# Products of the unit matrix with itself at three places in TensorE's program of a two-layer transformer-like kernel

## The edit

At three places TensorE multiplies the unit matrix by itself, 128x128 in float32, into a bank of PSUM whose content is not wanted: 12 times at the head of `values(0)`, 10 times at the head of `values(9)`, and 11 times ahead of `turn_maxima(0, 0)`. The results are overwritten. The wait for `pT_ready` moves ahead of the third place. Nothing else is altered.

```diff
+AWAKE = {0: 12, EARLY: 10}
+AWAKE_LAST = 11
...
+            def keep_awake(o, n):
+
+                for _ in range(n):
+                    pe.matmul(o[:, 0:P], ident[:, :], ident[:, :], start=True, stop=True)
+
...
             def values(i):
                 o = d_fill(attention_fill["values", i])
+                if i in AWAKE:
+                    keep_awake(o, AWAKE[i])
                 last = None
                 for b in range(0, i + 1, 4):
                     k = turn_probs(i, b)
...
+            pe.wait_ge(pT_ready, NT)
+            keep_awake(bank(2), AWAKE_LAST)
             turn_maxima(0, 0)
-            pe.wait_ge(pT_ready, NT)
             pe.wait_ge(mx_read, MU)
```

## The program it belongs to

```python
# layer 0, mixer: causal attention over all 2048 tokens
attn = jnp.einsum('bqk,bsk->bqs', Q, K) * scale
attn = jax.nn.softmax(jnp.where(causal[None, :, :], attn, -jnp.inf), axis=-1)
Z = jnp.einsum('bqs,bso->bqo', attn, V)
...
# layer 0, gate: a mixture of 8 experts, one for each token (argmax)
h = jax.nn.relu(xf @ W1[e] + b1[e])
out = out + m * (h @ W2[e] + b2[e])
...
# layer 1, mixer: attention within chunks of 64 tokens, 16 heads, plus a cross term
# layer 1, gate: four-head attention of all tokens over shared keys, then 9 experts
scores = jnp.einsum('bhsd,btd->bhst', Q, Kc) * scale
attn = jax.nn.softmax(scores, axis=-1)
out = jnp.einsum('bhst,btd->bhsd', attn, Vc)
```

## Baseline

| | |
|---|---|
| time, median of 3 runs | 684.98 us (683.83 to 686.69) |
| profiled execution, its own time | 686.1 us |
| its span in the profile | 684.0 us |
| mean granted TensorE clock | 0.96 of full |
| TensorE (matmul) busy | 616.4 us, 90% |
| VectorE busy | 483.8 us, 71% |
| ScalarE busy | 353.6 us, 52% |
| GpSimd busy | 356.1 us, 52% |
| chain of waits that ended last | TensorE 72%, VectorE 14%, "issue" 4%, ScalarE 4% |

### One profiled run, no edit

One profiled execution on the slowest core, in us unless ns is written; L12 is line 12 of the kernel. 1 busy time (PEld: TensorE's weight loads), 2 busy tenths in 40 slices (PEclk: granted clock), 3 DMA queues, 4 the chain that ended last, 5 costly groups with the idle time before them and its releaser, 6 DMA issues.

```text
span 684.0 us, 12559 instructions
## 1 busy us (share of the span) xinstructions
PE 616.4 (90%) x4496; PEld 411.5 (60%) x4497; DVE 483.8 (71%) x1140; ACT 353.6 (52%) x714; POOL 356.1 (52%) x369
## 2 busy tenths in 40 slices
PE   4874989975998999987899999999999999999996
PEld 2553679954765455645555555455545553688885
DVE  5763434541896677768877779888888884788996
ACT  2632355531585355543476677676666656433231
POOL 6517200046353641461478887888777778623311
PEclk9987899998999699999899999999999999999999
DMA  9701002211000000000000000000000000000101
GB/s 297 305 9 54 16 17 62 72 44 38 2 0 1 2 2 1 3 2 2 1 1 0 1 1 1 1 1 0 1 1 1 0 1 1 1 1 0 32 1 32
DMA packets 16616, 17.33 MB, mean 25 GB/s; under 512 B 1712, under 2 KB 15024, under 8 KB 16176
## 3 DMA queue, kind: packets, MB, share of 16 engines
q1 hardware_dynamic: 15536, 14.49, 6.4%
q0 software_dynamic: 1024, 2.10, 1.0%
HBM read 11.34 MB, written 5.24 MB: 24 GB/s over the span
## 4 chain that ended last, share of the span: by engine, by line
PE 72%; DVE 14%; issue 4%; ACT 4%; another core or an unknown queue 2%; DMA 2%; POOL 1%; SPq 0%; DVEq 0%; ACTq 0%
PE ps L2033 12%; PE ps L2023 9%; PE ps L2013 8%; PE ps L1757 5%; PE ps L2161 4%; DVE region L1078 4%; PE ps L1740 3%; PE ps L1844 3%; PE ps L2151 2%; PE ps L2153 2%; PE ps L2152 2%; PE ps L1926 2%; PE ps L1834 2%; DMA region<-slots_in 1%
## 5 line engine op out<-in xcount | busy, mean ns | idle before, releaser
L1078 DVE TENSOR_REDUCE region<-ps 128x1 f32<-128x512 f32 x256 | 160.7, 683 | 38.6 <-PE ps L2013 38.1
L1530 ACT ACTIVATE region<-ps 128x512 f32<-128x512 f32 x256 | 138.2, 600 | 58.7 <-PE ps L2023 58.7
L761 POOL TENSOR_TENSOR region<-region 128x512 f32<-128x512 f32 x80 | 109.1, 1366 | 42.3 <-ACT region L1530 38.6
L2023 PE MATMUL ps<-qmr,kr 98*128 98x512 f32 x256 | 111.9, 441 | 2.6 <-ACT region L1530 1.8
L2013 PE MATMUL ps<-kr,qmr 96*128 96x512 f32 x256 | 102.8, 411 | 2.0 <-DVE region L1078 1.6
L2033 PE MATMUL ps<-region 128*32 128x512 f32 x512 | 93.1, 608 | 0.0
L2040 PE MATMUL ps<-region,ones 128*32 128x512 f32 x192 | 92.9, 606 | 0.2 <-DVE region L1095 0.2
L766 POOL TENSOR_TENSOR region<-region 128x512 f32<-128x512 f32 x64 | 82.1, 1282 | 11.8 <-ACT region L1530 7.9
L2023 PEld LDWEIGHTS ps<-qmr,kr 98*128 98x128 f32 x256 | 48.7, 191 | 54.2 <-issue 28.4
L1757 PE MATMUL ps<-region 128*128 128x128 f32 x272 | 41.0, 300 | 21.7 <-issue 11.6
L2013 PEld LDWEIGHTS ps<-kr,qmr 96*128 96x128 f32 x256 | 49.0, 193 | 15.7 <-DVE region L1078 9.1
(11 more groups left out here) (283 smaller groups left out, 1235.7 us busy)
## 6 DMA issues: line engine op xcount, KB each, us to landing
region<-in_w SPq DMA_DIRECT2D x2, 2048.0 KB, 12.6
slots_in<-zeros SPq DMA_DIRECT2D x1, 1536.0 KB, 9.0
region<-slots_in SPq DMA_DIRECT2D x6, 256.0 KB, 2.9
slots_out<-og SPq DMA_DIRECT2D x6, 256.0 KB, 2.4
e<-in_e SPq DMA_DIRECT2D x1, 1152.0 KB, 15.5
x<-in_x SPq DMA_DIRECT2D x4, 256.0 KB, 3.7
out<-y SPq DMA_DIRECT2D x3, 256.0 KB, 2.3
e<-in_e SPq DMA_DIRECT2D x1, 576.0 KB, 16.4
```

Of the source, the lines that this page charges most:

```text
L761: ins = pool.tensor_tensor(o, held(tiles[0]), held(tiles[1]), ALU.add)
L1078: dve.tensor_reduce(mxp[:, u // HM, u % HM:u % HM + 1], bank(b), AX.X, ALU.max).then_inc(mx_read, 1)
L1530: act.activation(pm[:, t // 2, t % 2 * HM * P:(t % 2 + 1) * HM * P], bank(SCORE_BANKS[n % 3]), ACT.Exp, scale=SCM).then_inc(p_whole, 1)
L2023: pe.matmul(bank(SCORE_BANKS[n % 3]), kr[0:M_ROWS, t * P:(t + 1) * P], qr[0:M_ROWS, parity, :], start=True, stop=True).then_inc(st_filled, 1)
```

## A guess before measuring

Where the change acts, three stages were taken to run below TensorE's full clock after a pause. The terms 0.5 - 0.5 - 1.0 = -1 us gave 684.0 us against 684.98, range 681.3 to 688.5.

## Timing with the edit

New time over old: 1.0126, so slower.

The changed kernel takes 694.21 us (median of 10 runs, 691.05 to 698.0), the kernel before in the same measurements 685.35 us (median of 10, 682.76 to 689.07). The ratio is 1.0126, with a 95% interval of 1.0095 to 1.0156: slower by 6.5 to 10.7 us.

The account below looks back on a forecast made before the run.

Parts of the forecast that it names:

- That the products in the two attention stages come after the pause, as added work: First early and first late tile: products stand behind the score products, after the pause, adding 3.2 to 6.2 and 2.6 us.
- That ScalarE's long waits end with the indirect transfers, whatever TensorE does: Early tiles: TensorE's 7.55 us wait is for ScalarE, taken as held until the scatters are nearly done, regardless of TensorE.
- Net 0, at most -1: First late tile: 20 passes, about 2.6 us, are absorbed by a following 2.83 us wait; net 0, at most -1 us.
- A term put at -0.5 us: The first late tile's share in the forecast sum: delay absorbed, clock perhaps kept up over the next products; -0.5 us.
- The first early tile, "0 to +1 us": First early tile: twelve products cost 3.2 to 6.2 us, swallowed by a later 7.55 us wait; 0 to +1 us.
- The first maxima turned, "about -1 us, carried to the end": Ahead of the first turned maxima: 2.9 us of products fill a 3.10 us wait; faster turning and first scores, about -1 us.
- The slower case that the prediction named: Both attention stages: waits move with added work, adding 3 to 6 and 2.6 us; about 690 us; over 0.5% slower: 0.18.

## Review

### Why the prediction was wrong

The prediction gave 684.0 us, within 681.3 to 688.5; measured were 694.21 us. The main cause: at the first late tile the products stand behind TensorE's pause and push ScalarE's next copy into a time in which ScalarE is held (it does not run, though its input is ready) beside GpSimd's indirect gathers, so that work which used to be done within that time is done after it. With the ten products of this place alone the kernel was slower by a ratio of 1.0052 (1.003 to 1.0074), and the stage grew by 5.6 us for 2.39 us of products; with plain transfers in place of the gathers the same products cost the stage 2.2 us.

- **That the products in the two attention stages come after the pause, as added work: right.** The pauses of 2.93 and 2.50 us are unchanged after. Issued ahead of the wait instead, the same products filled the pauses to 0.26 and 0.27 us, and the kernel was back at a ratio of 1.0015 (0.9989 to 1.0041).
- **That ScalarE's long waits end with the indirect transfers, whatever TensorE does: right beside the gathers, looser beside the scatters.** In five traces of different kernels ScalarE's last hold ended 2.6 to 2.8 us after the last gather (for example 167.39 for 164.59, and 168.01 for 165.23 after a hold of 15.28 us); with the whole change it came free once at the last gather's end (166.94 for 166.86), and a last short hold ended 3.0 us after it. With plain transfers there was no hold in that stage. At the early tiles the end was less fixed: ScalarE's long hold ended 0.3 us before the last scatter's end in the kernel before (66.98 for 67.28), 0.5 us after it with the whole change (65.18 for 64.73), and 3.1 us before it with the early products alone (61.31 for 64.45).
- **That the wait therefore absorbs the delay ("Net 0, at most -1" at the first late tile): the step that failed.** The prediction set 2.6 us of products against a wait of 2.83 us. A wait with a fixed end absorbs a delay only if the same work is still done before it. ScalarE was not held at once: before, it ran its copies at 151.98, 7.2 us after the first gather began, and in spite of a hold of 3.1 us got through tile 10's exponentials. With the added products the copies came ready a little over 2 us later, and the first ran at 162.00, the second at 166.94. The score products of tile 11 and the turning of tile 10 moved from before 163.5 to after 171. In the trace that is +7.0 us for the stage, of which 1.1 us is a later start of the gathers. A term put at -0.5 us measured +3.6 us (2.1 to 5.1) by itself.
- **The first early tile, "0 to +1 us": too low in one trace, right in the other.** The stage took +3.8 us in the trace of the whole change, and +0.7 us in that with this place alone, whose time had a ratio of 1.002 (0.9994 to 1.0046). In both ScalarE was held one tile earlier in its work than before; it came free 22.9 us after the first score products in the one and 19.3 us in the other (22.2 us before). Why the end of the hold moved is not known.
- **The first maxima turned, "about -1 us, carried to the end": the local gain was there, and no gain is seen at the end.** The turning went from 1.09 to 0.64 us, and the way to the first scores was 0.45 us shorter. Then the clock fell anyway, now inside the score loop. From the first scores to the end it took 356.9 us, against 356.0 before and 357.3 and 357.4 in two other traces without these products, and 357.8 with these products alone. With this place alone the ratio was 1.0005 (0.9977 to 1.0032), an interval wide enough to hold a gain of 1 us.
- **The slower case that the prediction named pointed the right way, for another cause.** It said about 690 us, if ScalarE's waits were fetches that began when it reached them and so moved with the work. In the late stage they end with the gathers; what moves is the work, from before the hold to behind it.

What stays open: the three single places add up to a ratio of about 1.008 against 1.0126 for all. The gap of some 3.4 us is about what the intervals together allow, so whether the places add up is open. So is why the kernel with the late products alone lost 3.6 us (2.1 to 5.1) where its stage lost 5.6: in the profiled execution 2.7 us came back where a slow stretch of the clock in layer 1 stayed away, but most of the other executions were as fast at a lower mean clock. Why ScalarE is held at all is open too, and so is whether the hold belongs to the indirect addressing or to GpSimd issuing the transfers, as the plain ones differed in both.

### What to carry to other kernels

A filler belongs ahead of the semaphore wait it is meant to fill, not ahead of the work one has in mind: look up in the trace which instruction the idle time stands before. Do not take a long wait with a fixed end as room for a delay: ask what is done before it begins, and whether the delay pushes some of that across. And a clock kept up over one pause may fall a little later, as it did here inside the score loop, so look at the work behind the pause before booking a gain.

### What the runs showed of the hardware

- Beside GpSimd's indirect transfers ScalarE, and at times VectorE, did not run instructions whose inputs had been ready for 2 to 13 us (in the kernel before, VectorE's scaling of tile 9's values ran at 167.27, its products done at about 159). Beside the gathers this was seen from some 9 us after the first transfer, was not one unbroken hold, and ended on ScalarE 2.6 to 3.0 us after the last. With 16 plain transfers issued by SyncE it was absent, and the kernel 1.8% faster; that kernel does not bring the rows back to their tokens. The Trainium skill (SBUF — State Buffer, "SBUF: two separate sides") says that on the engine side only the port pair which VectorE and GpSimd share causes contention, and that ScalarE never waits there. By that rule a port of SBUF is not what held ScalarE; no run here tells what did.
- 2.6 us of unit-matrix products kept the granted clock at 1.00 over a pause of 3.1 us, but it fell to 0.50 at about 336.2, 1 us into the scores, for some 10 us, though TensorE was busy 10.00 of 10 us. The windows of the kernel after:

```profile
334.00:336.00 2.00, 1.22 (x7) 0.91 (x7) 1.90 (x2) 1.19 (x4) 0.00 (x0) 1.00 0.00 0
336.00:346.00 10.00, 10.00 (x27) 6.96 (x26) 9.12 (x16) 4.34 (x8) 5.05 (x4) 0.51 0.00 0
```

- The last 256 KB store of the experts' rows landed after 2.3 us in most traces and after 3.4 us (the whole change) and 4.1 us (the products ahead of the wait) in two, and the indirect gathers, which wait for it, began that much later. In these two a packet of an instruction queue moved while the store was under way (between 144.0 and 144.5, and between 142.0 and 142.5), in the others none did; whether it is the reason was not tested.
